# Finishing work of a selective scan, divided anew between VectorE, TensorE, ScalarE and GpSimd

## What was changed

The D term is no longer a VectorE operation: two matmuls with diag(D) (`d_diag`, made once by ScalarE) start each chunk's sum in PSUM. The gate `ga` is multiplied into `out_proj` and into `h` by GpSimd during the first chunk's steps, which also adds the gated `h` to `x`; for the finished chunk VectorE then only adds the projection to `x`. The second norm's scale and shift go to GpSimd for chunks 0 to 2. Squares and RMS rows on ScalarE are cut into halves on two steps each, and the pieces are hung on other steps: the transposes from step 10 to 13, and the copy of the transposed rows, which was on step 10 as well, to step 15.

```diff
+        d_diag = sb("d_diag", [P, 2, P])
...
-            if layer is not None:
@@ layernorm_rows
+            if layer is not None and shift is not None:
...
-        GATE_AT, X_AT, NORM_AT, SQUARES_AT, RMS_AT, TURN_AT = 0, 2, 5, 6, 8, 10
+        GATE_AT, X_AT, RSTD_AT, NORM_AT, SCALE_AT, SHIFT_AT = 0, 2, 4, 5, 7, 8
+        SQUARES_AT, RMS_AT, ROWS_AT, TURN_AT, COLS_AT = 9, 11, 12, 13, 15
...
@@ finish_vector
             if n == GATE_AT:
                 v.wait_ge(sem("read_summed"), NST * (c + 1))
                 for hf in range(2):
-                    chain(v.scalar_tensor_tensor(u[:, hf, tok], u[:, hf, tok], w("D", hf, hf + 1), bank(SUM_BANK + hf),
-                                                 ALU.mult, ALU.add))
-                    v.tensor_tensor(gate_s[:, hf, tok], u[:, hf, tok], gate_s[:, hf, tok],
+                    v.tensor_tensor(gate_s[:, hf, tok], bank(SUM_BANK + hf), gate_s[:, hf, tok],
                                     ALU.mult).then_inc(sem("gated_ready"), 1)
             if n == X_AT:
                 v.wait_ge(sem("mamba_out_ready"), c + 1)
                 po = bank(OUT_BANK).rearrange("p (t c) -> p t c", c=C)
-                chain(v.tensor_tensor(hn[:, rows, :], po, h[:, rows, :], ALU.add))
-                chain(v.tensor_tensor(hn[:, rows, :], hn[:, rows, :],
-                                      mod[:, 0, 2, :].unsqueeze(1).to_broadcast([P, 4, C]), ALU.mult))
-                chain(v.tensor_tensor(x[:, rows, :], x[:, rows, :], hn[:, rows, :], ALU.add))
+                v.wait_ge(sem("x_gated"), c + 1)
+                chain(v.tensor_tensor(x[:, rows, :], po, x[:, rows, :], ALU.add))
                 layernorm_stats(v, c)
             if n == NORM_AT:
-                layernorm_rows(v, chain, c, h, 0, 3)
+                layernorm_rows(v, chain, c, h, 0, 3 if c == NCH - 1 else None)
...
@@ mamba_scalar, before the scan
+            for hf in range(2):
+                s.activation(d_diag[:, hf, :], ident, ACT.Copy, scale=w("D", hf, hf + 1)).then_inc(sem("bc_sel_ready"), 1)
...
         def finish_scalar(s, c, n):
-            if n == SQUARES_AT:
-                squares_scalar(s, "b", c)
-            if n == RMS_AT:
-                rms_rows_scalar(s, "b", c)
-            if n == TURN_AT:
+            for half in range(2):
+                if n == SQUARES_AT + half:
+                    squares_scalar(s, "b", c, range(2 * half, 2 * half + 2))
+                if n == ROWS_AT + half:
+                    rms_rows_scalar(s, "b", c, range(2 * half, 2 * half + 2))
+            if n == COLS_AT:
                 turn_scalar(s, "b", c, w("n1"), at=OUT_BANK)
...
@@ accumulate (TensorE)
+                if n == 0:
+                    for hf in range(2):
+                        pe.matmul(bank(SUM_BANK + hf), d_diag[:, hf, :], u[:, hf, c * TC:(c + 1) * TC],
+                                  start=True, stop=False)
                 for hf in range(2):
                     i = pe.matmul(bank(SUM_BANK + hf), ident, read[:, it % 2, hf * TC:(hf + 1) * TC],
-                                  start=n == 0, stop=n == NST - 1)
+                                  start=False, stop=n == NST - 1)
...
@@ mamba_pool, each step, after the inflow
-                if c > 0 and n == X_AT + 2:
-                    rstd_pool(g, c - 1)
-                if c > 0 and n == NORM_AT + 2:
-                    rms_pool(g, "b", c - 1, 1.1920929e-07)
+                if c == 0:
+                    gate_first_pool(g, n)
+                else:
+                    finish_pool(g, c - 1, n)
...
+        def gate_first_pool(g, n):
+            gate = mod[:, 0, 2, :].unsqueeze(1)
+            if n == 2:
+                g.wait_ge(sem("gates_made"), 1)
+                out_proj = w("out_proj").rearrange("p (a b) -> p a b", a=2)
+                g.tensor_tensor(out_proj, out_proj, gate.to_broadcast([P, 2, C]), ALU.mult).then_inc(sem("gate_applied"), 1)
+            if n >= 4 and n < 4 + 2 * NCH:
+                c = (n - 4) // 2
+                rows = slice(4 * c, 4 * c + 4)
+                if n % 2 == 0:
+                    g.tensor_tensor(hn[:, rows, :], h[:, rows, :], gate.to_broadcast([P, 4, C]), ALU.mult)\
+                        .then_inc(sem("gate_applied"), 1)
+                else:
+                    g.wait_ge(sem("gate_applied"), c + 2)
+                    g.tensor_tensor(x[:, rows, :], x[:, rows, :], hn[:, rows, :], ALU.add).then_inc(sem("x_gated"), 1)
+
+        def finish_pool(g, c, n):
+            o = h[:, 4 * c:4 * c + 4, :]
+            if n == RSTD_AT:
+                rstd_pool(g, c)
+            if n == SCALE_AT:
+                g.wait_ge(sem("centred"), NT + 4 * (c + 1))
+                g.tensor_tensor(o, o, mod[:, 0, 4, :].unsqueeze(1).to_broadcast([P, 4, C]), ALU.mult)\
+                    .then_inc(sem("gate_applied"), 1)
+            if n == SHIFT_AT:
+                g.wait_ge(sem("gate_applied"), NCH + 1 + c + 1)
+                g.tensor_tensor(o, o, mod[:, 0, 3, :].unsqueeze(1).to_broadcast([P, 4, C]), ALU.add)\
+                    .then_inc(sem("h_rows_ready"), 1)
+            if n == RMS_AT:
+                rms_pool(g, "b", c, 1.1920929e-07)
```

More of the change, by code:

```diff
@@ L237, in adaln_layers_kernel, with squares_scalar, rms_rows_scalar @@
         ROOTS = "abm"
-        def squares_scalar(s, tag, c):
+        def squares_scalar(s, tag, c, tiles=range(4)):
             s.wait_ge(sem("h_rows_ready"), NCH * ROOTS.index(tag) + c + 1)
-            for t in range(4 * c, 4 * c + 4):
+            for t in [4 * c + j for j in tiles]:
                 s.activation(hn[:, t, :], h[:, t, :], ACT.Square, accum_out=ms[:, t:t + 1])\
                     .then_inc(sem("squares_ready"), 1)
-        def rms_rows_scalar(s, tag, c):
+        def rms_rows_scalar(s, tag, c, tiles=range(4)):
             n = NCH * ROOTS.index(tag) + c + 1
@@ L362, in gates_vector @@
                 chain(v.tensor_scalar(sign, sign, -1.0, None, ALU.add))
-                chain(v.tensor_tensor(mod[:, l, n, :], sign, size, ALU.mult))
+                v.tensor_tensor(mod[:, l, n, :], sign, size, ALU.mult).then_inc(sem("gates_made"), 1)
+                v.wait_ge(sem("gates_made"), 2 * l + (n + 1) // 3)
         def mamba_vector(v, chain):
@@ L576, in mamba_scalar @@
             copy_qk(s, 1)
-            finish_scalar(s, last, SQUARES_AT)
+            squares_scalar(s, "b", last)
             cols_qk(s, 0)
@@ L580, in mamba_scalar @@
             copy_qk(s, 2)
-            finish_scalar(s, last, RMS_AT)
+            rms_rows_scalar(s, "b", last)
             cols_qk(s, 1)
-            finish_scalar(s, last, TURN_AT)
+            finish_scalar(s, last, COLS_AT)
             root_qk(s, 2)
@@ L716, in mamba_tensor @@
             pe.wait_ge(sem("bc_stacked"), 2 * NCH)
-            pe.wait_ge(sem("bc_sel_ready"), 3)
+            pe.wait_ge(sem("bc_sel_ready"), 5)
             def widen(it, which):
@@ L769, in finish_tensor @@
                 pe.wait_ge(sem("gated_ready"), 2 * c + 2)
+                pe.wait_ge(sem("gate_applied"), 1)
                 if c > 0:
```

## The program it belongs to

```python
h = _layernorm(x) * (1 + ca) + sa
# _L0_attn_ref(h): u and res come from h by projection, convolution and SiLU
deltaA = exp(delta * A);  deltaB_u = (delta * u) * B
state = dA * state + dBu;  y = sum_n(state * C)       # 16 states n, step by step in time
y = (y + u * D) * silu(res)
attn = y @ out_proj_w.T + h
x = x + ga * attn                                      # ga: one gate for each column
h = _layernorm(x) * (1 + cb) + sb                      # modulation
h1 = h * rsqrt(mean(h * h) + eps) * n1_w               # input of causal attention
```

## Baseline

| | us |
|---|---|
| median of 3 runs | 1231.45 |
| lowest, highest | 1228.69, 1235.19 |
| profiled execution, its own time | 1226.91 |
| span of its trace | 1225.1 |
| VectorE busy in the span | 812.2 (66%) |
| TensorE matmul busy | 874.0 (71%) |
| ScalarE busy | 657.9 (54%) |
| GpSimd busy | 252.3 (21%) |

### Its profile

One profiled execution on the slowest core, in us unless ns is written; L12 is line 12 of the kernel. 1 busy time (PEld: TensorE's weight loads), 2 busy tenths in 40 slices (PEclk: granted clock), 3 DMA queues, 4 the chain that ended last, 5 costly groups with the idle time before them and its releaser, 6 DMA issues. The chain is left out here.

```text
span 1225.1 us, 17466 instructions
## 1 busy us (share of the span) xinstructions
PE 874.0 (71%) x6267; PEld 435.7 (36%) x6267; DVE 812.2 (66%) x2624; ACT 657.9 (54%) x1025; POOL 252.3 (21%) x138
## 2 busy tenths in 40 slices
PE   3645665766665479999999999996576677461764
PEld 1212232322323223322222226563474555351454
DVE  6789998998988612123110014435697999999897
ACT  6574534454343458889999993223554433330422
POOL 2045645555452000000000000001062222100000
PEclk7878977878778779999999999998878676775688
DMA  5000000000000464020000000000000000000000
GB/s 199 0 1 0 1 1 0 1 1 0 1 1 6 107 116 70 1 29 1 1 2 1 1 1 1 1 1 1 2 1 2 2 2 2 2 1 1 1 10 26
DMA packets 14120, 18.12 MB, mean 15 GB/s; under 512 B 1118, under 2 KB 12830, under 8 KB 13774
## 3 DMA queue, kind: packets, MB, share of 16 engines
q1 hardware_dynamic: 14030, 16.97, 6.0%
HBM read 12.47 MB, written 4.49 MB: 14 GB/s over the span
## 5 line engine op out<-in xcount | busy, mean ns | idle before, releaser
L1077 ACT ACTIVATE arena<-ps 128x1024 f32<-128x1024 f32 (+3 forms) x320 | 262.7, 915 | 33.4 <-PE ps L1126 28.2
L803 POOL TENSOR_TENSOR arena<-arena 128x1024 f32<-128x1024 f32 x64 | 152.0, 2376 | 117.6 <-DVE arena L450 100.9
L450 DVE TENSOR_TENSOR_SCAN arena<-ps,arena 128x512 f32<-128x512 f32 x128 | 155.1, 1253 | 15.5 <-ACT ps L565 15.4
L738 PE MATMUL ps<-arena,pack 128*128 128x512 f32 x256 | 146.9, 702 | 11.2 <-DVE arena L494 8.0
L1126 PE MATMUL ps<-arena 128*32 128x512 f32 (+3 forms) x1280 | 151.2, 545 | 0.0
L1106 PE MATMUL ps<-arena 51*128 51x512 bf16 (+3 forms) x640 | 107.6, 356 | 27.9 <-ACT arena L1077 14.1
L729 PE MATMUL ps<-arena 96*128 96x512 bf16 x128 | 48.3, 465 | 105.6 <-DVE arena L457 93.9
L565 ACT ACTIVATE ps<-arena 128x512 f32<-128x512 f32 x128 | 86.9, 688 | 51.4 <-DVE arena L450 50.5
L959 DVE COPY arena<-ps 128x512 f32<-128x512 f32 x16 | 11.1, 692 | 132.4 <-PE ps L1126 132.4
L738 PEld LDWEIGHTS ps<-arena,pack 128*128 128x128 f32 x256 | 58.3, 230 | 66.2 <-issue 53.9
L1106 PEld LDWEIGHTS ps<-arena 51*128 51x128 bf16 x640 | 28.0, 93 | 148.6 <-ACT arena L1077 126.9
(11 more groups left out here) (295 smaller groups left out, 1699.9 us busy)
## 6 DMA issues: line engine op xcount, KB each, us to landing
arena<-k_parts_dram SPq DMA_DIRECT2D x48, 64.0 KB
arena<-q_parts_dram SPq DMA_DIRECT2D x48, 64.0 KB
pack<-in_pack_dram SPq DMA_DIRECT2D x1, 1600.0 KB, 9.8
q_parts_dram<-arena SPq DMA_DIRECT2D x4, 384.0 KB, 4.1
k_parts_dram<-arena SPq DMA_DIRECT2D x4, 384.0 KB, 10.6
pack<-in_pack_dram SPq DMA_DIRECT2D x1, 1238.5 KB, 12.0
out_dram<-x SPq DMA_DIRECT2D x4, 256.0 KB, 2.3
pack<-in_pack_dram SPq DMA_DIRECT2D x1, 833.5 KB, 4.8
```

The lines of the kernel that those rows point to most:

```text
L450: v.tensor_tensor_scan(states[:, it % 2, hf, :], bank(DECAY_BANK + hf), inflow[:, it % 2, hf * TC:(hf + 1) * TC], first, ALU.mult, ALU.add ...
L738: i = pe.matmul(bank(SUM_BANK + hf), ident, read[:, it % 2, hf * TC:(hf + 1) * TC], start=n == 0, stop=n == NST - 1)
L803: g.tensor_tensor(inflow[:, it % 2, :].rearrange("p (a t) -> p a t", a=2), du[:, :, c * TC:(c + 1) * TC], b_wide[:, it % 2, :].unsqueeze(1 ...
L1077: s.activation(probs[:, k % 4, :, q0:CH], b[:, :, q0:CH], ACT.Exp, scale=HD ** -0.5)\
```

## A guess before measuring

VectorE was taken to pace the scan, at about 3.6 us a step. Gains of 13 + 16 + 2 less 3 made 28 us, from 1231.5 to 1203 us; likeliest 1202, range 1191 to 1213 us.

## Timing with the edit

Faster: a run takes 2.5% less time than it did.

The kernel after takes 1202.5 us (median of 4 runs, 1188.1 to 1204.8) where the kernel before, beside it, took 1230.1 us: a ratio of 0.975, 95% interval 0.970 to 0.980. The profiled execution of the kernel after took 1204.8 us, its span is 1203.0 us.

What follows compares the result with a forecast made beforehand.

Steps and rivals of the forecast that it cites:

- The stop behind the transposes: In the scan, ScalarE's copy waits for TensorE's transposes and delays the next decay; moving it two steps back gains 13 us.
- The rival: For the copy moved alone: the wait returns elsewhere, the stage stays within 4 us of 279.3 us; no chance given.
- VectorE's work: Within the scan, VectorE loses 5.4 us of operations per finished chunk, for three chunks a gain of 16 us.
- The costs: GpSimd's 512-element passes and two more TensorE matmuls ahead of the output projection: 1 us per chunk, 3 us lost.
- two matmuls of 0.71 us: TensorE's added work ahead of the output projection, which VectorE awaits sooner; part of the 3 us allowed.
- The part behind the scan: The last chunk loses about 2.9 us of VectorE work behind the scan, where other work overlaps: 2 us gained.
- The strongest way to a slower kernel: Longer TensorE and GpSimd queues make each of four chunks a new stop of about 10 us: 1240 us; slower 0.02.

## Afterwards

### Why the prediction was right, and which terms were off

The time came out as forecast: 1202 us was said, 1202.5 us was measured, and the mechanism is the one that was named. That it agrees to 1 us is luck. The scan stage gained 30 us in the profiled executions, where the terms for it (13 + 16 - 3) came to 26 us, and a lower TensorE clock ahead of the scan, which the sum didn't contain, took 7.2 us back. Other executions of the same program took 1188 to 1205 us.

**Main cause.** VectorE paced the scan before, and it lost time there in two ways of about equal size. From the first scan to the end of the stage it took 280.6 us before and 250.6 us after. VectorE's busy time in it fell from 262.0 to 246.8 us (15.2 us of work), and its idle time from 18.6 to 3.8 us (14.8 us of waits): together the 30.0 us. With only the copy of the transposed rows moved two steps behind the transposes, and all of VectorE's work kept (262.0 us busy), the stage was 14.0 us shorter and the kernel took 1218.2 us instead of 1230.8 us. With the new division of work and the copy put back on the transposes' step, three stops of 4.1 to 4.4 us returned.

**The stop behind the transposes: 13 us said, 15.0 us found.** The step was that ScalarE waits in its order for TensorE's transposes while the next decay stands behind, three times 4.57 us; the three stops took 4.57, 4.58 and 4.36 us. The scans' wait for ScalarE went from 15.4 to 0.4 us: three short waits beside the stops, 1.9 us together, went too. That the halved squares and RMS rows on ScalarE did this is not shown, since no run has them alone. The rival, that the wait would turn up elsewhere, is refuted by the run with the copy alone (1.4 us of wait left).

**VectorE's work: 16 us said, 15.2 us found, by errors that met.** The step was that every operation taken from VectorE shortens the stage by its time. The two D operations (4.4 us in three chunks), the gate's product in x (6.6 us, where 1.8 us a chunk was said), the addition (2.1 us), scale and shift (4.2 us) went: 17.3 us. Only the D operations were put back by themselves; the others are read from the rows. The gate product of the scan's output, which now reads PSUM, took 1.6 us less, which wasn't counted. Against that, part of the 6.6 us was never work. The gate's product in x is 0.69 us when GpSimd rests, and 2.0 to 2.5 us beside the product by which GpSimd makes the inflow. In the profile after, such a wait met a later VectorE operation, the addition of eps: 0.17 us each before, 1.44 us after, 3.8 us more in three chunks. One chunk after shows it, with the diag(D) matmuls (L742) ahead of it:

```profile
165.14 3.34 PE L742 MATMUL ps<-arena,d_diag 128*128 128x512 f32 x4 [0.68 <-DVE arena L496]
...
173.44 2.35 POOL L811 TENSOR_TENSOR arena<-arena 128x1024 f32<-128x1024 f32 x1 [3.58 <-ACT arena L553]
173.96 0.38 DVE L214 BATCH_NORM_AGGREGATE mv<-stat 128x2 f32<-128x6 f32 x4
174.37 1.44 DVE L217 TENSOR_SCALAR var<-mv 128x4 f32<-128x4 f32 x1
175.73 2.44 DVE L454 TENSOR_TENSOR_SCAN arena<-ps,arena 128x512 f32<-128x512 f32 x2
```

GpSimd's product runs from 173.44 to 175.79 us, and VectorE's addition, four elements in each partition, ends at 175.81 us. The Trainium skill says in the GPSIMD Engine Reference, Specifications, that GpSimd's SBUF interfaces are shared with VectorE, with contention when VectorE has two SBUF inputs or works in a two-port mode. The trace agrees for two inputs: the gate product took 0.69 to 1.10 us with both inputs in SBUF and 0.68 to 0.69 us with one in PSUM. That the addition of eps is of the other kind, no row here names. With eps added by GpSimd itself the stage was 3.6 us shorter than in this profile and 1.7 us shorter than in a second profile of the kernel after, in which the additions took 1.8 us in all.

Whether the addition is held goes with TensorE's clock. This is the same chunk in that second profile:

```profile
160.94 1.96 PE L742 MATMUL ps<-arena,d_diag 128*128 128x512 f32 x4 [0.68 <-DVE arena L496]
...
167.54 2.36 POOL L811 TENSOR_TENSOR arena<-arena 128x1024 f32<-128x1024 f32 x1 [1.88 <-ACT arena L553]
...
169.99 0.17 DVE L217 TENSOR_SCALAR var<-mv 128x4 f32<-128x4 f32 x1
```

Here the diag(D) matmuls took 1.96 us at a granted clock of 1.00, instead of 3.34 us at 0.55; GpSimd's product, which waits for a copy by ScalarE of what TensorE makes behind them, came earlier and ended at 169.90 us, ahead of the addition. In the four profiles of kernels with diag(D) and with eps on VectorE, the addition took 1.44 or 1.45 us in the six chunks whose diag(D) matmuls took 3.2 to 3.6 us, and 0.17 us in the six with 1.96 us. So the wait is not simply handed on: by the order of these rows it comes back where the longer queue of TensorE, at the low clock, pushes GpSimd's product onto this operation.

**The costs: 3 us said, 1.1 to 1.9 us of stops found, at another place, beside the held addition.** It was feared that GpSimd's passes and TensorE's longer queue would cost 1 us for each chunk. GpSimd's 512-element passes took 1.27 us (1.2 said), and in the first chunk it worked back to back, one product and one pass each 3.54 us, against VectorE's step there of 3.51 us; no scan shows a wait for it. The output projection came in time: VectorE idled 0.3 us in all ahead of the addition to x. TensorE's part was sized too small: "two matmuls of 0.71 us" stand in the trace as four records for each chunk, 0.78 to 1.06 us each in the first profile and 0.59 to 1.06 us in the second (16 records for the eight matmuls with diag(D); the 0.71 us was the mean of one record, too). They cost one stop of 1.1 us in the first profile and 1.9 us in the second, in the scan's first steps, where the granted clock was still 0.50 when they ran; with the D term back on VectorE this stop was gone. On balance the diag(D) matmuls are worth 2.9 us of the stage, one profile against one, not the 6.0 us that VectorE's rows promise (4.4 us for the D operations, 1.6 us for the shorter gate product).

**The part behind the scan: 2 us said.** VectorE's work there is shorter by the 2.9 us that were named, but the stretch from the last scan to the first softmax exponential went from 62.3 to 61.1 us, and in other profiles of nearly the same code it took 58.3 to 65.2 us. The term can't be confirmed to better than that.

**What wasn't in the sum: the clock ahead of the scan, 7.2 us.** In the profiled execution the projections at 60 to 76 us, which the change doesn't touch, ran at a granted clock of 0.50 instead of 0.97, and the scan began at 102.9 instead of 95.7 us. Run again, the same program began it at 97.9 us, with the low clock until about 66 us, and its executions took 1190.9 to 1204.2 us. Kernels with small edits behind that point began it at 92.5 and 95.2 us. Over the eight profiles of this case the start of the scan goes with the mean granted clock between 28 and 72 us, whichever the kernel: 102.9 us at 0.77, 98.1 us at 0.82 (the kernel before with the copy moved, whose clock was 0.53 at 40 to 44 us), 97.9 us at 0.83, 94.6 to 95.7 us at 0.89 to 0.91, and 92.5 us at 0.96. So this is a spread between executions, by which the gain is some 27 us in one and 40 us in another. TensorE's busy time in the 4 us ahead of the stretch was 2.09 us in both profiles, so these rows don't say what brings the low clock. The Trainium skill says in TensorE: Matmul & The Clock Gate, Part 1, that the number of matmuls at the low clock varies from run to run of one kernel; these runs agree, here for a stretch behind the kernel's start. The same part of the Trainium skill puts the penalty of the ramp below 1% of a typical span; the trace agrees, with 5.0 us (0.4%) between the starts of the scan in two profiles of one program. Its executions differ by more, 13 us or 1.1%, and where the rest of that arises no profile here shows. Whether the 0.55 us by which diag(D) shifts the first stages makes the low clock likelier stays open: with the two ScalarE passes that make diag(D) moved to a later place all four executions were short (1187.8 to 1193.2 us), but so were the four with eps on GpSimd and the passes in their old place (1185.4 to 1191.8 us). Attention's exponentials, which the change doesn't touch either, took 3.1 us more in the profile after, and 295.1 to 298.6 us in the other profiles; why is open.

The strongest way to a slower kernel, new stops of about 10 us in each chunk, left no sign: in the profile after, no scan waited for another engine behind the first steps.

### What to carry to other kernels

When engines work in order, look at where a consumer is hung relative to its producer before dividing work anew: a copy on the step of the transposes that feed it held up everything behind it on its engine, and moving it by two steps gave 14 us, almost as much as all the work taken off the pacing engine. When an operation's time is well above its quiet time (2.2 us against 0.69 us), count only the quiet time as gain, since another operation may meet the wait instead. And compare stages by their own length, not by totals: here a stage gained 30 us, while the total of one program moved by 13 us between executions, and in two profiles of it the clock ahead of that stage moved its start by 5 us.

### What the runs showed of the hardware

- A VectorE operation on 128x4 elements was held until the end of the GpSimd instruction then running: 1.44 us instead of 0.17 us, ending 0.02 to 0.03 us behind GpSimd's product in each of three chunks. Where GpSimd's product had ended before, it took 0.17 us.
- The same program, executed six times on one chip, took 1190.9 to 1204.2 us; in two profiles of it the granted clock at 60 to 76 us was 0.50 and 0.79, and its scan began at 102.9 and 97.9 us.
